# The last four scan units of a mamba stage move into the next pass of a three-stage loop

### What does this kernel compute?

```python
x = _layernorm(x + attn(x))                   # 16 heads, causal
x = _layernorm(x + mlstm(x, ctx, ctx))        # 8 heads
x = _layernorm(x + ffn(x))                    # 16 gated columns
x = _layernorm(x + mamba(x))                  # below
x = _layernorm(x + xattn(ctx, ctx, x, mask))  # 16 heads
x = _layernorm(x + moe(x))                    # attention over the picked half of the tokens

# mamba: 512 channels, 16 states
xi, z = split(x @ in_proj.T)
xc = silu(causal_conv(xi))                    # 4 taps
dt_lo, Bp, Cp = split(xc @ x_proj.T)
dt = softplus(dt_lo @ dt_proj.T + b)
h_t = exp(dt_t * A) * h_(t-1) + dt_t * B_t * x_t
y_t = sum_n(h_t * C_t)
out = ((y + Dp * xc) * silu(z)) @ out_proj.T
```

### What does the change do?

The units 12 to 15, `mamba_y3`, `mamba_out` and `mamba_ln` of sequence b-1 leave SECOND and become the first steps of THIRD, so that they run in the body after, where the sequence is b-2. Units are counted anew in each body (`nth`): 12 to 15 come first, as 0 to 3, and the units 0 to 11 of the next sequence follow as 4 to 15. ORDER is a new list. Steps of the new mamba that write buffers which the four units read wait for them (`rest`), and so do the steps of cross attention that read `x4`.

```diff
+CUT = 12
+def units(a, b):
+
+    return [s for u in range(a, b + 2) for s in
+            ([f"mamba_s{u - 2}"] if u - 2 >= a else []) + ([f"mamba_m{u}"] if u < b else [])
+            + ([f"mamba_c{u - 1}"] if a <= u - 1 < b else []) + ([f"mamba_u{u}"] if u < b else [])
+            + ([f"mamba_y{(u - 2) // NP}"] if u - 2 >= a and (u - 2) % NP == NP - 1 else [])]
+SECOND = (["mamba_x", "mamba_xi", "mamba_z", "mamba_conv", "mamba_bc", "mamba_dt", "mamba_sp"] + units(0, CUT))
+THIRD = (units(CUT, NU) + ["mamba_out", "mamba_ln", "xattn_c", "xattn_x", "xattn_kv", "xattn_q", "xattn_s0"]
...
 ORDER = """
-    mamba_x xattn_x attn0_x mamba_xi mamba_z attn0_q mamba_conv xattn_q xattn_c mamba_bc mamba_dt mamba_sp attn0_k
-    xattn_kv attn0_s0 attn0_s1 xattn_s0 xattn_s1 attn0_t0 xattn_s2 xattn_t0 attn0_s2 attn0_s3 attn0_t1 xattn_s3
-    xattn_t1 attn0_t2 xattn_t2 xattn_t3 mamba_m0 attn0_t3 mamba_m1 mamba_u0 mamba_u1 attn0_v mlstm_c attn0_s4
...
-    mamba_m14 mamba_m15 mamba_s12 mamba_u14 mamba_u15 mamba_s13 mamba_c14 mamba_c15 ffn0_out mamba_y3 moe_ln ffn0_ln
-    mamba_s14 mamba_s15 mamba_out ffn0_res mamba_ln
+    mamba_m12 mamba_m13 attn0_x mamba_u12 mamba_u13 attn0_q mamba_c12 attn0_k mamba_c13 mamba_m14 mamba_m15
+    mamba_u14 mamba_u15 mamba_c14 mamba_x mamba_s12 mamba_s13 attn0_v mamba_c15 attn0_s0 mamba_xi attn0_s1 mamba_s14
+    mamba_y3 mamba_s15 attn0_s2 mamba_z mamba_conv attn0_t0 mamba_out mamba_ln xattn_c attn0_t1 mamba_bc attn0_t2
+    xattn_x mamba_dt attn0_s3 xattn_kv mamba_sp attn0_o0 xattn_q mlstm_c attn0_s4 attn0_t3 xattn_s0 xattn_s1
+    attn0_s5 xattn_t0 xattn_s2 attn0_t4 attn0_s6 attn0_s7 attn0_t5 xattn_s3 xattn_t1 xattn_t2 mamba_m0 mamba_m1
...
+    mamba_s8 mamba_m10 mamba_s9 ffn0_m3 mamba_m11 mamba_u10 moe_out mamba_u11 mamba_c10 mamba_c11 moe_y ffn0_out
+    moe_ln ffn0_ln mamba_y2 mamba_s10 ffn0_res mamba_s11
 """.split()
+def nth(steps, u):
+
+    return u - CUT if u >= CUT else u + rest(steps)
+def rest(steps):
+
+    return NU - CUT if "mamba_out" in steps else 0
...
                         elif s == "xattn_x":
+                            pe.wait_ge(sig("x4_ready"), 2)
                             transposes("x4T", x4)
...
                         elif s == "mamba_x":
+                            if rest(steps):
+                                act.wait_ge(sig("dBx_ready"), rest(steps))
                             copy_out("x3T", mT)
                         elif s == "mamba_xi":
+                            if rest(steps):
+                                act.wait_ge(sig("dA_ready"), rest(steps))
+                                act.wait_ge(sig("y_summed"), rest(steps))
...
                         elif s == "mamba_z":
+                            if rest(steps):
+                                act.wait_ge(sig("yb_ready"), rest(steps) // NP)
...
                             act.wait_ge(sig("conv_ready"), 1)
+                            if rest(steps):
+                                ring.made(act, "y3")
                             A(xc, cvF, ACT.Silu).then_inc(sig("xc_ready"), 1)
...
                             dve.wait_ge(sig("xp_zeroed"), 1)
+                            if rest(steps):
+                                dve.wait_ge(sig("y_summed"), rest(steps))
                             for ct in range(JI):
...
-                            if u >= 2:
-                                dve.wait_ge(sig("y_summed"), u - 1)
-                            TTn(hs[u % 2], dxR[ct % 2], brep[:, ng, :].unsqueeze(1).to_broadcast([P, 4, T]),
+                            if k >= 2:
+                                dve.wait_ge(sig("y_summed"), k - 1)
+                            TTn(hs[k % 2], dxR[ct % 2], brep[:, ng, :].unsqueeze(1).to_broadcast([P, 4, T]),
                                 ALU.mult).then_inc(sig("dBx_ready"), 1)
...
+                            if rest(steps):
+                                pool.wait_ge(sig("x4_ready"), 2)
                             pool.tensor_copy(x3b[:, :, :], x3[:, :, :]).then_inc(sig("x3b_ready"), 1)
...
-                        elif s in ("mamba_u4", "mamba_u8"):
-                            sp.wait_ge(sig("scanned"), int(s[7:]))
-                            rep(int(s[7:]) // NP + 1)
+                        elif s in ("mamba_y0", "mamba_y1"):
+                            ct = int(s[7:])
+                            sp.wait_ge(sig("scanned"), nth(steps, NP * ct) + NP)
+                            rep(ct + 2)
...
-                def turn(first, third):
+                def turn(first, second, third):
...
+                    if second:
+                        for n in ("dt", "dx"):
+                            for i in range(2):
+                                sp.wait_ge(sig(f"{n}_loaded{i}"), 32)
```

More of the change, by code:

```diff
@@ L99 @@
 ORDER = """
-    mamba_x xattn_x attn0_x mamba_xi mamba_z attn0_q mamba_conv xattn_q xattn_c mamba_bc mamba_dt mamba_sp attn0_k
-    xattn_kv attn0_s0 attn0_s1 xattn_s0 xattn_s1 attn0_t0 xattn_s2 xattn_t0 attn0_s2 attn0_s3 attn0_t1 xattn_s3
-    xattn_t1 attn0_t2 xattn_t2 xattn_t3 mamba_m0 attn0_t3 mamba_m1 mamba_u0 mamba_u1 attn0_v mlstm_c attn0_s4
-    attn0_s5 mamba_c0 mamba_c1 mamba_m2 mamba_m3 mamba_u2 xattn_o0 mamba_s0 mamba_s1 attn0_o0 attn0_t4 attn0_t5
-    mamba_u3 attn0_o1 attn0_s6 attn0_s7 xattn_s4 mamba_c2 mamba_c3 xattn_s5 mamba_m4 mamba_y0 mamba_m5 attn0_t6
@@ L105 @@
[L105 to L109, removed]
@@ L110 @@
-    mlstm_var mamba_s9 mamba_m11 mamba_s10 moe_t0 moe_s2 moe_s3 mlstm_hn moe_t1 moe_t2 mlstm_ln moe_t3 mamba_u11
-    moe_o0 moe_o1 mamba_c11 ffn0_x moe_out mamba_m12 mamba_s11 mamba_y2 mamba_m13 mamba_u12 mamba_u13 ffn0_in
-    ffn0_gate mamba_c12 mamba_c13 ffn0_top moe_y ffn0_c0 ffn0_c1 ffn0_c2 ffn0_c3 ffn0_m0 ffn0_m1 ffn0_m2 ffn0_m3
-    mamba_m14 mamba_m15 mamba_s12 mamba_u14 mamba_u15 mamba_s13 mamba_c14 mamba_c15 ffn0_out mamba_y3 moe_ln ffn0_ln
-    mamba_s14 mamba_s15 mamba_out ffn0_res mamba_ln
+    mamba_m12 mamba_m13 attn0_x mamba_u12 mamba_u13 attn0_q mamba_c12 attn0_k mamba_c13 mamba_m14 mamba_m15
@@ new lines @@
+    mamba_u14 mamba_u15 mamba_c14 mamba_x mamba_s12 mamba_s13 attn0_v mamba_c15 attn0_s0 mamba_xi attn0_s1 mamba_s14
+    mamba_y3 mamba_s15 attn0_s2 mamba_z mamba_conv attn0_t0 mamba_out mamba_ln xattn_c attn0_t1 mamba_bc attn0_t2
+    xattn_x mamba_dt attn0_s3 xattn_kv mamba_sp attn0_o0 xattn_q mlstm_c attn0_s4 attn0_t3 xattn_s0 xattn_s1
+    attn0_s5 xattn_t0 xattn_s2 attn0_t4 attn0_s6 attn0_s7 attn0_t5 xattn_s3 xattn_t1 xattn_t2 mamba_m0 mamba_m1
+    attn0_o1 attn0_t6 attn0_t7 mamba_u0 attn0_o2 attn0_o3 mamba_c0 mamba_u1 xattn_t3 xattn_s4 xattn_s5 mamba_c1
@@ new lines @@
+    attn0_out mamba_s0 mamba_m2 mamba_m3 attn0_ln mamba_u2 mamba_s1 xattn_o0 xattn_t4 mlstm_x mamba_u3 xattn_s6
+    xattn_s7 mamba_c2 mlstm_gates mamba_c3 mamba_m4 xattn_t5 mlstm_scans mamba_s2 mamba_s3 xattn_t6 xattn_t7
+    mamba_u4 mlstm_acol mlstm_p0 mamba_m5 mlstm_p1 mamba_u5 mlstm_p2 mamba_c4 mlstm_p3 mamba_y0 mlstm_o0 mlstm_ebc
+    mlstm_o1 xattn_o1 mamba_s4 mamba_c5 mlstm_mean mamba_m6 xattn_out mamba_m7 mamba_s5 mlstm_var mlstm_hn mamba_u6
+    mlstm_ln mamba_u7 xattn_ln ffn0_x moe_gate mamba_c6 mamba_c7 ffn0_in ffn0_c0 moe_rank ffn0_gate mamba_m8
@@ L115 @@
+    mamba_m9 mamba_u8 mamba_u9 mamba_s6 ffn0_c1 ffn0_c2 mamba_s7 moe_pick ffn0_c3 moe_qkv ffn0_top moe_s0 moe_s1
+    mamba_c8 ffn0_m0 moe_s2 moe_s3 mamba_c9 moe_t0 moe_t1 moe_t2 moe_t3 ffn0_m1 mamba_y1 ffn0_m2 moe_o0 moe_o1
+    mamba_s8 mamba_m10 mamba_s9 ffn0_m3 mamba_m11 mamba_u10 moe_out mamba_u11 mamba_c10 mamba_c11 moe_y ffn0_out
+    moe_ln ffn0_ln mamba_y2 mamba_s10 ffn0_res mamba_s11
 """.split()
 assert sorted(ORDER) == sorted(FIRST + SECOND + THIRD)
+def nth(steps, u):
+    return u - CUT if u >= CUT else u + rest(steps)
@@ L634, in run @@
                             u = int(s[7:])
[L635 to L638, removed]
+                            k, ng = nth(steps, u), u % NP
+                            pe.wait_ge(sig("hc_ready"), k + 1)
+                            if ng == 0 and k:
+                                pe.wait_ge(sig("y_taken"), k // NP)
                             for g in range(4):
-                                last = mm(ybank[32 * g:32 * g + 32, 0:T], sumi[:, :], hs[u % 2][:, g, :],
+                                last = mm(ybank[32 * g:32 * g + 32, 0:T], sumi[:, :], hs[k % 2][:, g, :],
                                           start=(ng == 0), stop=(ng == NP - 1))
@@ L643, in run @@
                         elif s == "mamba_out":
-                            pe.wait_ge(sig("yb_ready"), 4)
+                            pe.wait_ge(sig("yb_ready"), rest(steps) // NP)
                             tokens("y3", xc, W["wout"], JI)
                         elif s == "xattn_x":
+                            pe.wait_ge(sig("x4_ready"), 2)
                             transposes("x4T", x4)
@@ L981, in run @@
                             u = int(s[7:])
-                            ct, ng = u // NP, u % NP
```

(51 more changed lines are left out.)

### What did one profiled run look like?

One profiled execution on the slowest core, in us unless ns is written; L12 is line 12 of the kernel. 1 busy time (PEld: TensorE's weight loads), 2 busy tenths in 40 slices (PEclk: granted clock), 3 DMA queues, 4 the chain that ended last, 5 costly groups with the idle time before them and its releaser, 6 DMA issues.

```text
span 7053.4 us, 106774 instructions
## 1 busy us (share of the span) xinstructions
PE 5565.6 (79%) x40130; PEld 3835.2 (54%) x40130; DVE 5248.9 (74%) x8234; ACT 3563.8 (51%) x8903; POOL 273.2 (4%) x239
## 2 busy tenths in 40 slices
PE   5688787888778887778887788887788887788865
PEld 3455555555555555555555555555555555555543
DVE  2677778777778777788777787777887777877776
ACT  2455554555455555545555455555555555454543
POOL 0000000000000000000000000000000000000000
PEclk7688888888888888888888888888888888888877
DMA  1111111111101111111111111111111111111110
GB/s 59 51 52 40 48 42 43 50 47 43 48 33 50 53 42 48 41 41 50 53 37 49 38 44 53 47 43 46 38 46 53 43 49 41 39 50 53 37 49 15
DMA packets 132078, 318.29 MB, mean 45 GB/s; under 512 B 12577, under 2 KB 80313, under 8 KB 123217
## 3 DMA queue, kind: packets, MB, share of 16 engines
q1 hardware_dynamic: 131536, 310.76, 13.4%
HBM read 267.69 MB, written 42.99 MB: 44 GB/s over the span
## 4 chain that ended last, share of the span: by engine, by line
DMA 29%; DVE 26%; PE 25%; issue 8%; ACT 7%; SPq 3%; POOL 2%; DVEq 0%; ACTq 0%
DMA x<-in_x 18%; DMA second<-dx_rows 6%; PE bank L406 5%; DMA dx_rows<-second 4%; DVE second L1322 3%; DVE second L1310 3%; PE bank L674 3%; DVE second L1317 3%; SPq L1639 2%; DVE first L1198 2%; PE bank L446 2%; POOL first L1500 1%; PE ybank L640 1%; PE bank L481 1%; PE bank L397 1%
## 5 line engine op out<-in xcount | busy, mean ns | idle before, releaser
L1317 DVE TENSOR_TENSOR_SCAN second<-second 128x1024 f32<-128x1024 f32 x512 | 1177.5, 2321 | 2.9 <-ACT second L988 2.8
L988 ACT ACTIVATE second<-second,anew 128x255 f32<-128x255 f32 x2048 | 856.3, 501 | 60.4 <-DMA second<-dt_rows 51.4
L1310 DVE TENSOR_TENSOR second<-second 128x1024 f32<-128x1024 f32 x512 | 617.9, 1218 | 331.5 <-DMA second<-dx_rows 242.0
L1322 DVE TENSOR_TENSOR second<-second 128x1024 f32<-128x1024 f32 x512 | 628.2, 1252 | 0.0
L1017 ACT ACTIVATE third<-bank,xnm 128x256 f32<-128x256 f32 x1024 | 397.5, 478 | 289.2 <-DVE xnm L1366 288.0
L640 PE MATMUL ybank<-second,sumi 128*32 128x256 f32 x4096 | 372.4, 458 | 169.7 <-DVE second L1322 169.3
L873 ACT ACTIVATE first<-bank,nmx 128x256 f32<-128x256 f32 x512 | 245.9, 480 | 500.0 <-DVE nmx L1143 497.4
L1366 DVE TENSOR_REDUCE xnm<-bank 128x4 f32<-128x1024 f32 x256 | 309.9, 1221 | 106.9 <-PE bank L674 106.3
L397 PE MATMUL bank<-ident,x 128*128 128x128 f32 x640 | 130.2, 365 | 314.9 <-issue 218.4
L674 PE MATMUL bank<-third 32*128 32x256 f32 x2048 | 343.1, 459 | 0.0
L1286 DVE TENSOR_SCALAR second<-second,convw,convb 128x256 f32<-128x256 f32 x128 | 44.2, 409 | 370.5 <-ACT second L834 370.5
(11 more groups left out here) (292 smaller groups left out, 12542.1 us busy)
## 6 DMA issues: line engine op xcount, KB each, us to landing
second<-dt_rows SPq DMA_DIRECT2D x128, 512.0 KB
second<-dx_rows SPq DMA_DIRECT2D x128, 512.0 KB
first<-in_wproj SPq DMA_DIRECT2D x32, 1024.0 KB, 4.9
first<-in_wcols SPq DMA_DIRECT2D x32, 1024.0 KB, 4.8
second<-bc_rows SPq DMA_DIRECT2D x256, 128.0 KB, 3.0
dt_rows<-second SPq DMA_DIRECT2D x128, 128.0 KB
dx_rows<-second SPq DMA_DIRECT2D x128, 128.0 KB
x<-in_x SPq DMA_DIRECT2D x33, 256.0 KB, 2.8
```

What stands on the lines that cost most here:

```text
L988: last = A(dA[u % 2][:, g, 1:T], dtR[ct % 2][:, g, 1:T], ACT.Exp, scale=anew[:, 4 * ct + g, ng:ng + 1])
L1310: TTn(hs[u % 2], dxR[ct % 2], brep[:, ng, :].unsqueeze(1).to_broadcast([P, 4, T]), ALU.mult).then_inc(sig("dBx_ready"), 1)
L1317: dve.tensor_tensor_scan(flat, dA[u % 2].rearrange("p g t -> p (g t)"), flat, 0.0, ALU.mult, ALU.add).then_inc(sig("scanned"), 1)
L1322: TTn(hs[u % 2], hs[u % 2], crep[:, u % NP, :].unsqueeze(1).to_broadcast([P, 4, T]), ALU.mult).then_inc(sig("hc_ready"), 1)
```

### How fast was the old version?

| | before |
|---|---|
| median of 3 runs | 7050.86 us (7035.72 to 7061.73) |
| profiled execution, its span | 7055.1 us, 7053.4 us |
| TensorE busy, mean granted clock | 5565.6 us (79%), 0.834 |
| VectorE busy | 5248.9 us (74%) |
| ScalarE busy | 3563.8 us (51%) |
| GpSimd busy | 273.2 us (4%) |

### What was predicted before the run?

The loop body, about 216 us with neither VectorE nor TensorE full, bounds the kernel. First unit at 74 us plus 126 us makes 200 us; 11 us kept in 30 bodies is 330 us: 6720 us, 8 in 10 between 6560 and 6930.

### Did it help?

The kernel now needs 2.4% less time.

| | before | after |
|---|---|---|
| median | 7051.32 us (7035.72 to 7061.73) | 6879.09 us (6876.88 to 6882.06) |
| ratio, 95% interval | | 0.9758 (0.9739 to 0.9776) |
| span of the profiled execution | 7053.4 us | 6877.2 us |
| TensorE busy, granted clock | 5565.6 us (79%), 0.834 | 5378.2 us (78%), 0.829 |
| VectorE busy | 5248.9 us (74%) | 5292.2 us (77%) |

What follows compares the result with a forecast made beforehand.

Steps and rivals of the forecast that it cites:

- the idle head can take the units: Body's head: VectorE idles 28.6 us in 60.5 us; four units needing nothing of the new body give it 19.2 us work.
- the stretch behind the first unit: Rest of the body after the new sequence's first scan unit: 155 us falls to about 126 us.
- the length of the head: Body start to the new sequence's first unit: grows from 60.5 to about 74 us.
- The chain behind the convolution: New mamba from convolution to first scan unit: stays 47.5 us, as before the change.
- The start of the convolution: In the body's head: about 27 us after the body's start in place of 13, as new mamba steps follow the four units.
- The allowance: Of 15 us won a body, part is lost in TensorE, 80% busy, and cross attention starting some 25 us later; 11 us stay.
- The ends: Four short runs at both ends of the kernel about cancel: the last grows by four units, two others shrink.
- The strongest way to be slower: Delayed mamba and third stage hit the body's end, units cannot overlap ffn0 and moe: 220 us body, about 7170 us; slower 0.10.

### Why was the prediction right about the side and twice too large?

**Main cause.** The kernel went from 7051.32 to 6879.09 us because the four scan units cost less at the head of a body, the time up to the first unit of the new sequence, than at its end. Leaving out their work took 8.92 us from each body of the kernel before and 3.40 us from each body of the changed one, by one run each; the difference, 5.52 us, is most of the 6.20 us by which a body became shorter (214.29 to 208.09 us). At the head VectorE scans while TensorE projects attention 0; without the units VectorE waits 20.36 us there for the first scores, and the convolution of the new sequence starts only 2.1 us earlier.

**Right, with a condition: the idle head can take the units.** It was forecast that work which needs nothing of the new body fills the waits at the body's start. It does, but only with TensorE work beside it: with the units as a block ahead of the old order, TensorE waited 18.41 and 6.85 us for their results and the kernel took 7520.36 us. The Trainium skill, in "Perfetto Trace Analysis", section "Optimization Strategy", holds that interleaving regimes with different most-contended engines may help; here the same move gave 0.976 of the time before with interleaving and 1.068 without.

**Right in size, in part by luck: the stretch behind the first unit.** It was forecast to fall from 155 to about 126 us, as 19.2 us of units, some 5 us of mamba's tail and some 5 us of attention leave it, and it fell from 155.88 to 126.75 us. VectorE's work in it fell by 25.3 us (139.91 to 114.62), its idle time by 3.8 us. But less work alone doesn't make it that much shorter: without the units' work a body of the kernel before became only 8.92 us shorter, as VectorE then waited 3.10 and 7.27 us for ffn0 where it had waited 2.07 us. The forecast gave such waits no term. The changed kernel was spared them; with the units moved as a block and the old order behind them they came (3.08 and 7.27 us), and that stretch was 141.1 us. In the new order attention 0 runs ahead in the longer head, by which ffn0 can be ready earlier; no run shows this step by itself. The forecast gain, 330 us, was more than leaving the four units out of the kernel before altogether brought (7040.94 to 6766.71 us, 274 us).

**Wrong: the length of the head.** The convolution was forecast 27 us behind the start of the last write of the body before, and the first unit 47.5 us behind the convolution. They came at 30.8 us and 51.6 us behind it, 82.3 us in place of 74. This is the term that was mis-sized: the body was to take 200 us, with 11 of the 15 us won kept after an allowance, and took 208.1 us, 6.2 us less than before.

- The chain behind the convolution was taken over unchanged from the old order. In the new one the softplus stands behind a score step of attention 0 and cross attention's keys: ScalarE had the dt projection done at 3528.86 us and reached the softplus at 3532.32 us, 3.46 us later. With that one step moved ahead the kernel took 6777.02 us, 102 us less. That is 102 of the 158 us that the change fell short of the forecast gain of 330 us. The Trainium skill, "Perfetto Trace Analysis", section "Tensor Engine Instruction (MATMUL, LD_WEIGHTS)", calls ScalarE's and VectorE's queues strict FIFO; the trace agrees, the ready softplus waited behind both.
- The start of the convolution was put down to the units. Without them it came 27.90 us after the last write of the body before ended, only 2.1 us earlier: TensorE restarts 4.0 us after that write (4.5 us in the changed kernel) and then works with one gap of 0.69 us through attention 0's projections and scores and mamba's projection.

**The allowance.** Part of the gain was to be lost to TensorE's load and to the later start of cross attention. No run shows that either costs anything; what was shown lies in the two points above.

**The ends.** The short runs were to cancel about. What lies ahead of the loop's first x load lost 24.9 us, what lies behind its last gained 28.5 us. About 17 us of either is the load itself, which in the bodies shown stands 175.7 us behind the start in the kernel before and 158.3 us in the changed one.

**The strongest way to be slower.** A later mamba chain and a later third stage were to run into the end of the body. The chain came 21.8 us later, but the stretch behind it lost 29.1 us. With the units moved as a block a body did become longer, 228.93 us.

**Open.** Whether the new order could have gained anything with the units at the end of their body: put into the old places it made cross attention's context load late (38.6 us of TensorE's wait in a body) and took 9809.74 us, which says nothing on that. The 0.68 us a body not accounted for by the units bound it only in kernels without them. Nor is it shown how much of the 8.92 us is TensorE's clock, which was granted at 0.834 with the units at the end of the body and at 0.852 without them.

### What carries over to other kernels?

The price of work on an engine is not its busy time but what the body loses when it is taken out: 19.2 us of scans a body cost 8.92 us in one place and 3.40 us in the other. Leaving work out of the kernel as it stands shows what its place costs before a schedule is rebuilt. When work is moved to fill a gap, put independent work for the other engines beside it, and walk the chain that ends the gap again in the new order, on every queue: here one step behind two others on ScalarE that it doesn't need cost 102 us.

### What did the runs show that was not expected?

- About half of the scans at the end of the body stood in time that VectorE would have spent waiting for ffn0's matmuls (3.10 and 7.27 us in a body without them, 2.07 us with them), though VectorE looked full there, 139.91 of 155.88 us.
- With the units as a block TensorE was granted 0.59 of its clock over the 40.07 us in which it worked 17.77 us, and the sums of two units took 2.21 us; with attention's projections beside them the clock was 0.82 and the same 16 matmuls took 1.07 us.
- After the end of a body of the changed kernel VectorE restarts in 3.36 us; TensorE needed 4.45 us from VectorE's last write, and had then been idle for 11.88 us.
